# Turning the pair sums of a cross attention back to rows: a product that folds, or plain transposes and a VectorE addition

**Profiler page.** One profiled execution on the slowest core, in us unless ns is written; L12 is line 12 of the kernel. 1 busy time (PEld: TensorE's weight loads), 2 busy tenths in 40 slices (PEclk: granted clock), 3 DMA queues, 4 the chain that ended last, 5 costly groups with the idle time before them and its releaser, 6 DMA issues.

```text
span 91.3 us, 2679 instructions; the slowest of 8 cores (90.1 to 91.3 us)
## 1 busy us (share of the span) xinstructions
PE 81.6 (89%) x1073; PEld 49.6 (54%) x1073; DVE 67.3 (74%) x184; ACT 51.9 (57%) x116; POOL 22.7 (25%) x63
## 2 busy tenths in 40 slices
PE   5989599999999999789879999998999899988990
PEld 1315354374464789432336676665667586655470
DVE  5547899959969653599999999999999402267841
ACT  4025119930164224952587999999789959202850
POOL 6348799920000002601251601101010100003000
DMA  1879920568999998000000000000000000000001
GB/s 35 128 179 271 322 83 0 201 175 203 286 206 295 207 179 290 24 0 0 4 0 11 0 7 0 7 0 0 7 0 7 0 0 0 7 0 0 4 0 29
DMA packets 3308, 7.22 MB, mean 79 GB/s; under 512 B 480, under 2 KB 1504, under 8 KB 3296
## 3 DMA queue, kind: packets, MB, share of 16 engines
q1 hardware_dynamic: 2720, 5.82, 24.3%
q10 hardware_dynamic: 576, 1.24, 5.8%
HBM read 5.76 MB, written 1.30 MB: 77 GB/s over the span
## 4 chain that ended last, share of the span: by engine, by line
PE 61%; DVE 21%; ACT 5%; issue 5%; DMA 3%; POOL 2%; DVEq 0%; POOLq 0%
PE p_y L911 13%; DVE set_max L1357 10%; PE p_sc L859 10%; PE p_mx L839 4%; PE p_mx L608 4%; PE p_mx L571 3%; ACT k_part L1052 3%; DMA xin<-in_x 3%; PE p_mx L922 2%; PE p_mx L629 2%; POOL rstd L459 1%; ACT probs L1154 1%; PE p_mx L652 1%; PE p_sc L1014 1%; PE p_sc L849 1%
## 5 line engine op out<-in xcount | busy, mean ns | idle before, releaser
L1357 DVE TENSOR_REDUCE set_max<-p_mx 128x2 f32<-128x802 f32 x32 | 30.2, 987 | 0.9 <-PE p_mx L839 0.5
L1154 ACT ACTIVATE probs<-p_sc 128x512 f32<-128x512 f32 x48 | 26.8, 595 | 3.5 <-PE p_sc L859 2.6
L859 PE MATMUL p_sc<-Qm,Kx 64*128 64x128 bf16 (+1 forms) x208 | 13.9, 219 | 1.1 <-ACT probs L1154 0.9
L911 PE MATMUL p_y<-probs,Vx 128*32 128x128 f32 (+1 forms) x392 | 14.3, 270 | 0.0
L839 PE MATMUL p_mx<-Kx,Qx 64*128 64x401 bf16 x64 | 11.9, 334 | 1.4 <-DVE set_max L1357 0.6
L859 PEld LDWEIGHTS p_sc<-Qm,Kx 64*128 64x128 bf16 (+1 forms) x208 | 8.5, 94 | 7.0 <-ACT probs L1154 3.4
L911 PEld LDWEIGHTS p_y<-probs,Vx 128*32 128x32 f32 (+1 forms) x392 | 9.4, 109 | 2.6 <-ACT probs L1154 0.9
L525 POOL CAST q_terms<-xmax 128x2 bf16<-128x2 f32 x8 | 1.5, 192 | 26.7 <-DVE xmax L1363 26.7
L1052 ACT ACTIVATE k_part<-p_mx,col 128x1024 bf16<-128x1024 f32 (+1 forms) x6 | 5.2, 928 | 3.7 <-PE p_mx L571 3.6
L551 PE MATMUL p_mx<-warm 128*128 128x512 bf16 x14 | 5.7, 553 | 1.0 <-DVE warm L1218 1.0
L1277 DVE CUSTOM_DVE_ANT_0 raw<-p_mx,penalty 128x256 f32<-128x256 f32 x16 | 5.7, 420 | 0.9 <-PE p_mx L608 0.9
(11 more groups left out here) (266 smaller groups left out, 157.0 us busy)
## 6 DMA issues: line engine op xcount, KB each, us to landing
scr_k<-k_part SPq DMA_DIRECT2D x3, 400.2 KB, 2.7
Kx<-scr_k ACTq DMA_DIRECT2D x3, 400.2 KB, 8.7
Kx<-scr_k SPq DMA_DIRECT2D x3, 400.2 KB, 10.1
w<-in_w_all SPq DMA_DIRECT2D x1, 960.0 KB, 11.5
ctx_sb<-in_ctxT SPq DMA_DIRECT2D x1, 512.0 KB, 8.2
mask<-in_masks SPq DMA_DIRECT2D x1, 358.0 KB, 6.0
rowb<-in_row_bias SPq DMA_DIRECT2D x1, 324.0 KB, 8.9
ctx_sb<-in_ctxT SPq DMA_DIRECT2D x1, 288.5 KB, 8.5
```

The lines of the kernel that those rows point to most:

```text
L859: return pe.matmul(sc_bank(unit(n, s))[0:keys, c0:c0 + OWN], Kx[rows, p, c * P:c * P + keys], Qm[rows, p, :], start=True, stop=True)
L911: mm = pe.matmul(y_bank[part][tile0:tile0 + VCOLS, y0 + q0:y0 + q0 + width], Vx[0:rows, v0:v0 + VCOLS], probs[0:rows, (2 * n + s) % PROBS, ...
L1154: nc.scalar.activation(probs[0:rows, e + s, 0:width], sc_bank(unit(n, s))[0:rows, 0:width], ACT.Exp).then_inc(bank_done, 1)
L1357: nc.vector.tensor_reduce(set_max[:, p % 2, :, u:u + 1], p_mx[:, 2 - 2 * (idx % 2):4 - 2 * (idx % 2), 0:PIECE], AX.X, ALU.max).then_inc(se ...
```

**Timings so far.**

| | us |
|---|---|
| median of three runs | 93.63 |
| lowest and highest | 92.66, 94.83 |
| the profiled execution's own time | 93.08 |
| its span on the slowest core (others 90.1 to 90.9) | 91.3 |
| TensorE busy | 81.6 (89%) |
| VectorE busy | 67.3 (74%) |
| ScalarE busy | 51.9 (57%) |
| chain that ended last, share of TensorE | 61% |
| chain that ended last, share of VectorE | 21% |

**Task.**

```python
x = x + _L0_attn_ref(_layernorm(x), ...)
...
q = proj(Q, Wq, bq)                       # Q = layernorm(x), 16 heads of 8
k = proj(K, Wk, bk)                       # K = V = context, 1601 rows
v = proj(V, Wv, bv)
scores = jnp.einsum('bhqd,bhkd->bhqk', q, k) / np.sqrt(Dk)
attn = jax.nn.softmax(scores, axis=-1)
out = jnp.einsum('bhqk,bhkd->bhqd', attn, v)
out = out.transpose(0, 2, 1, 3).reshape(B, -1, D)
x = x + (jnp.einsum('bsd,de->bse', out, Wo.T) + bo)
...
x = x + _L0_ffn_ref(_layernorm(x), ...)   # router, 8 routed and 2 shared experts
```

**Change tried.** The finished pairs (parts 0 and 1) were turned by a product with a constant matrix `fold`, which gave 32 columns a pair and added the two parities in the same step. Now each pair is turned by a transpose against the identity, 128 columns a pair, into two banks (`pairs_bank`); VectorE copies the even parity to `ysum`, adds the odd one, and then divides as before, once for each part. The turns of part 0 stand later in TensorE's program, behind the scores of the last pair's third step. The denominators of the last pair come from a product of their own (`p_den`), ahead of the product that brings its centred projection. Of the early pairs' two projections, the centred one (`early_bank[1]`) is made first, and the plain one after the last pair's centred product; VectorE adds them to `x1b` in two separate operations (`add_early`). GpSimd no longer builds `fold`. Context lines are cut.

```diff
@@ -96,7 +96,6 @@
 Y_PARTS = [range(0, NP // 2), range(NP // 2, NP - 1), range(NP - 1, NP)]
-FOLD = 16
 KBANKS = [(k0, min(BANK, S - k0)) for k0 in range(0, S, BANK)]
@@ -257,7 +256,7 @@
         yT = sb("yT", [P, NP, OWN])
-        fold = sb("fold", [P, 2, FOLD])
+        ysum = sb("ysum", [P, 2 * LAST, D + 1])
@@ -300,15 +299,16 @@
         hT_bank = {n: bank for n, bank in zip(BLOCK_ORDER, (p_y, p_s0, p_s1, p_mx[:, 1], p_mx[:, 3]))}
-        p_early = p_y[:, OWN:OWN + 2 * C]
-        y_rows = p_mx[:, 1, 0:H * FOLD]
+        early_bank = [p_mx[:, 2, 0:C], p_y[:, OWN:OWN + C]]
+        pairs_bank = [p_mx[:, 1], p_mx[:, 2]]
+        p_den = p_mx[:, 1, 0:2]
...
         ctx_in = [sem(f"ctx_in{i}") for i in range(len(KHALVES))]
-        const_step, fold_step, ident_ready, consts_ready, cols_ready = (
-            sem(n) for n in ("const_step", "fold_step", "ident_ready", "consts_ready", "cols_ready"))
+        const_step, ident_ready, consts_ready, cols_ready = (
+            sem(n) for n in ("const_step", "ident_ready", "consts_ready", "cols_ready"))
         warm_ready, kx_cleared, terms_cleared, pads_ready = (
@@ -346,7 +346,7 @@
         bank_made, bank_done, summed = sem("bank_made"), sem("bank_done"), sem("summed")
-        yT_kept, xy_made = sem("yT_kept"), sem("xy_made")
+        yT_kept, xy_made, xy_summed, den_made = (sem(n) for n in ("yT_kept", "xy_made", "xy_summed", "den_made"))
         wo_step, wo_ready, late_ready = (sem(n) for n in ("wo_step", "wo_ready", "late_ready"))
@@ -493,12 +493,6 @@
-            nc.gpsimd.memset(fold[:], 0.0).then_inc(fold_step, 1)
-            for i in range(PARITY):
-                pool.wait_ge(fold_step, i + 1)
-                nc.gpsimd.affine_select(out=fold[:], in_=fold[:], compare_op=ALU.not_equal, fill=1.0,
-                                        base=-2 * VCOLS * i, pattern=[[-VCOLS, 2], [-1, FOLD]],
-                                        channel_multiplier=1).then_inc(fold_step, 1)
             nc.gpsimd.memset(logits[:, E_RT:], HUGE).then_inc(pads_ready, 1)
@@ -786,11 +780,11 @@
-            def turn_rows(k, width):
-                pe.wait_ge(yrow_ready[k], 1)
+            def turn_rows(k, width, parts):
+                pe.wait_ge(yrow_ready[k], parts)
                 pe.transpose(p_y[0:width, 0:OWN], yrow[k][:, 0:width], ident[:]).then_inc(ycT_made[k], 1)
-            turn_rows("s", C)
+            turn_rows("s", C, 1)
             cross_values(0, slice(3, 4))
@@ -913,14 +907,12 @@
-            def fold_sums(part):
-
-                pe.wait_ge(fold_step, 1 + PARITY)
+            def turn_pairs(part):
+
                 pe.wait_ge(set_taken, NP * SETS)
                 pe.wait_ge(yT_kept, part + 1)
-                for p in Y_PARTS[part]:
-                    mm = pe.matmul(y_rows[:, 2 * p * FOLD:2 * (p + 1) * FOLD], yT[:, p, :],
-                                   fold[:].rearrange("p s c -> p (s c)"), start=True, stop=True)
+                for i, p in enumerate(Y_PARTS[part]):
+                    mm = pe.transpose(pairs_bank[part][:, i * P:(i + 1) * P], yT[:, p, :], ident[:])
                 mm.then_inc(xy_made, 1)
@@ -964,27 +956,29 @@
                 elif i == 2 and p != Y_PARTS[1][0]:
+                    if p == LAST:
+                        turn_pairs(0)
                     sums(n - 2)
...
                     keep_warm(p_y[:, :], 2)
-                if n == STEPS * LAST:
-                    fold_sums(0)
-            fold_sums(1)
+            turn_pairs(1)
             sums(len(PLAN) - 3)
             sums(len(PLAN) - 2)
-            turn_rows("x", EARLY_C)
+            turn_rows("x", EARLY_C, 2)
             sums(len(PLAN) - 1)
...
             pe.wait_ge(ycT_kept["x"], 1)
-            pe.matmul(p_early[:, 0:C], ycT["x"][0:EARLY_C, :], w[0:EARLY_C, W_XO:W_XO + C], start=True, stop=True)
-            pe.matmul(p_early[:, C:2 * C], ycT["x"][0:EARLY_C, :], wo_c[0:EARLY_C, :], start=True,
+            pe.matmul(early_bank[1], ycT["x"][0:EARLY_C, :], wo_c[0:EARLY_C, :], start=True,
                       stop=True).then_inc(proj_made["x"], 1)
...
             pe.wait_ge(yT_kept, 3)
-            pe.matmul(p_s0[:, 0:2 * C + 2], yT[:, LAST, :], w_late_c[:], start=True, stop=True).then_inc(z_made, 1)
+            pe.matmul(p_den, yT[:, LAST, :], w_late_c[:, 2 * C:], start=True, stop=True).then_inc(den_made, 1)
+            pe.matmul(p_s0[:, 0:2 * C], yT[:, LAST, :], w_late_c[:, 0:2 * C], start=True, stop=True).then_inc(z_made, 1)
+            pe.matmul(early_bank[0], ycT["x"][0:EARLY_C, :], w[0:EARLY_C, W_XO:W_XO + C], start=True,
+                      stop=True).then_inc(proj_made["x"], 1)
             pe.matmul(p_s1[:, 0:2 * C], yT[:, LAST, :], w_late[:], start=True, stop=True).then_inc(z_made, 1)
@@ -995,12 +989,12 @@
             pe.matmul(p_h1[:], x2cT[:], w[:, W_1:W_1 + NB_RT * P], start=True, stop=True).then_inc(h1_made, 1)
+            pe.wait_ge(x2_early_ready, 2)
             for i in range(2):
...
             order = BLOCK_ORDER
-            pe.wait_ge(x2_early_ready, 1)
             pe.wait_ge(x2_step, 3)
@@ -1381,18 +1375,36 @@
+            def norm_pairs(part):
+
+                pairs = Y_PARTS[part]
+                h0, h1 = 2 * pairs[0], 2 * (pairs[-1] + 1)
+                even, odd = (pairs_bank[part][:, 0:len(pairs) * P].rearrange(
+                    "p (g i s c) -> p g i s c", i=PARITY, s=2, c=VCOLS)[:, :, i, :, 0:D + 1] for i in range(PARITY))
+                both = ysum[:, h0:h1].rearrange("p (g s) c -> p g s c", s=2)
+                dve.wait_ge(xy_made, part + 1)
+                nc.vector.tensor_copy(both, even).then_inc(xy_summed, 1)
+                dve.wait_ge(xy_summed, 2 * part + 1)
+                nc.vector.tensor_tensor(both, both, odd, ALU.add).then_inc(xy_summed, 1)
+                dve.wait_ge(xy_summed, 2 * part + 2)
+                norm_sums("x", ysum[:], h0, h1)
+
             keep_sums(1)
-            dve.wait_ge(xy_made, 2)
-            norm_sums("x", y_rows.rearrange("p (h c) -> p h c", c=FOLD), 0, 2 * LAST)
+            norm_pairs(0)
+            norm_pairs(1)
+
+            def add_early(part):
+                nc.vector.tensor_tensor(x2_early[:, part], early_bank[part], x1b[:, part], ALU.add).then_inc(x2_early_ready, 1)
+
             dve.wait_ge(x1b_step, 3)
             dve.wait_ge(proj_made["x"], 1)
-            nc.vector.tensor_tensor(x2_early[:].rearrange("p i n -> p (i n)"), p_early,
-                                    x1b[:].rearrange("p i n -> p (i n)"), ALU.add).then_inc(x2_early_ready, 1)
-
-            dve.wait_ge(z_made, 1)
-            nc.vector.reciprocal(den_last[:], p_s0[:, 2 * C:2 * C + 2]).then_inc(z_den, 1)
+            add_early(1)
+
+            dve.wait_ge(den_made, 1)
+            nc.vector.reciprocal(den_last[:], p_den).then_inc(z_den, 1)
             dve.wait_ge(z_den, 1)
             dve.wait_ge(x2_early_ready, 1)
+            dve.wait_ge(z_made, 1)
@@ -1406,6 +1418,9 @@
                                            var3[:]).then_inc(var3_ready, 1)
+            dve.wait_ge(proj_made["x"], 2)
+            add_early(0)
+            dve.wait_ge(x2_early_ready, 2)
             dve.wait_ge(z_made, 2)
```

**Outcome.** Run time went down by 1.5%.

| | before | after |
|---|---|---|
| median of 20 runs, us | 93.66 | 93.71 |
| lowest | 92.44 | 91.47 |
| ratio, 95% interval | | 0.985 (0.980 to 0.990) |
| span of the profiled core | 91.3 | 90.1 |
| last pair's row product to last addition, all eight cores | 17.31 to 17.34 | 16.51 to 16.53 |

The account below looks back on a forecast made before the run. TensorE was taken to bound the last 18 us, where the change acts. The terms 0.7 + 0.1 - 0.15 + 0.3 made about 1.0 us less, so 92.6 us, with a range of 91.7 to 93.6 us.

Parts of the forecast that it names:

- Turns 0.7 us less on TensorE: Last pair's chain: folds hold it 1.01 and 0.79 us; seven transposes at 0.16 us cost about 1.1 us, 0.7 us less.
- ScalarE starts earlier, worth only 0.1 us: Last pair's second step: scores first end ScalarE's 0.95 us idle, but only some 0.1 us of exponential waiting leaves the chain.
- VectorE's two more operations for each part, 0.1 to 0.2 us more: Before the turn back: part 1's four operations take 1.1 to 1.2 us against 1.01 us of sums, adding 0.1 to 0.2 us.
- The new order of products at the end, 0.3 us less: Behind the turn back: plain projection (0.46 us) and half the 0.42 us addition leave, denominators' product adds 0.25 us; 0.3 us less.
- The late addition falls into VectorE's idle time: At the end: the late addition of 0.3 us falls into time in which VectorE waits for TensorE.
- The way to the other side: Strongest contrary case: all eight VectorE operations stand ahead of the turn back at 0.3 us or more, giving 93.9 us.

**Why the prediction was right, and where a term was wrong.**

The main cause is TensorE's time in the turns. Each finished pair of heads was turned by a float32 product, which the trace shows as two matmuls with two weight loads; the transpose is one of each. Seven pairs took 1.01 + 0.79 = 1.80 us before and 0.58 + 0.48 = 1.06 us after, on the chain that sets the end. Two runs show it: with the transposes and VectorE's addition alone the stretch from the last pair's row product to the last addition fell from 17.32 to 16.67 us, and with the whole change kept but each turn made by a product with the identity it was 17.40 us.

The forecast was 1.0 us less, 92.6 us. The ratio of 0.985 (0.980 to 0.990) makes it 1.4 us (0.9 to 1.9) and 92.2 us, the executions with all cores at full clock make it 0.9 us, and the stretch that the change touches fell by 0.80 us. The mechanism was right in its largest term. That the total came out as near as it did is partly luck: the forecast's terms sum to 0.95 us and the measured ones to 0.81 us, one term was 0.26 us too large, the other three were 0.02 to 0.07 us too careful, and something ahead of the stretch that no term stood for gave the rest. Point by point:

- *Turns 0.7 us less on TensorE.* Measured 0.74 us in the kernel after. The price of 0.16 us for a transpose was read from one in the tail, and in a row they took 0.145 to 0.16 us.
- *ScalarE starts earlier, worth only 0.1 us.* Measured 0.12 us with the order changed alone, although all of ScalarE's idle 0.95 us went. TensorE was busy with the folds while ScalarE stood idle; only the last full exponentials had reached the chain, for 0.61 us, and with the order changed 0.57 us of TensorE's own sums stand in their place.
- *VectorE's two more operations for each part, 0.1 to 0.2 us more.* Measured 0.08 us (with the transposes and VectorE's addition alone TensorE's turns took 0.73 us less and the stretch 0.65 us less), in a form that was not forecast. VectorE's four operations on part 1 (pairs 4 to 6) were done 0.05 us before TensorE's sums, from 76.83 to 77.76 us, since each took 0.19 to 0.21 us and not the 0.27 us of the larger ones before. Most of what was lost is the loading of weights ahead: the turn back took 0.34 us on the chain where it had taken 0.27 us. The Trainium skill, "VectorE: DVE Perf Modes", in its section on the TRN2 errata, says that operations that read from SBUF pay a fixed extra latency per instruction. This trace agrees: a multiplication of 48 elements a partition took 0.21 us and one of 128 elements (`hid`) 0.29 us, so most of a small operation does not depend on its length.
- *The new order of products at the end, 0.3 us less.* This is the term that was mis-sized: the whole gain is 0.04 us. The forecast took 0.46 us, the time of the early pairs' plain projection, as what leaves the path. But that time belongs to whichever projection comes first: the centred one, put first, took the same 0.46 us. What left was the second projection at 0.24 us. The denominators' own product, forecast at 0.25 us from no row, took 0.17 us of that. And before, VectorE's addition (0.42 us) and reciprocal (0.12 us) stood on the chain, with the last pair's product running beside them; now they are short and off it, but the product itself ends last and puts 0.55 us there. So 0.46 + 0.24 and then 0.66 us to the addition of the last pair's part became 0.46 + 0.17 + 0.55 and then 0.14 us: 1.36 and 1.32 us.
- *The late addition falls into VectorE's idle time.* It did: VectorE waited 0.49 us for the logits' product before and 0.17 us after, and the logits started 0.80 us earlier in the stretch, as all else.
- *The way to the other side*, that all eight of VectorE's operations would end up in series ahead of the turn back, did not come: those on part 0 (pairs 0 to 3) ran from 75.61 to 76.60 us, and VectorE then waited 0.23 us for part 1's turns.

The parts that were run alone or beside each other account for the stretch: 0.65 us by the transposes with VectorE's addition, 0.12 us by the order, and 0.04 us by the new end, which is 0.81 us of 0.80. Outside the stretch something is left: the time with all cores at full clock fell by 0.9 us, and the median span of all cores at full clock by 1.0 to 1.1 us (90.5 or 90.6 to 89.5 us, the latter from other runs). This 0.1 to 0.3 us lies ahead of the stretch and was not tied to any part. With GpSimd's dropped work put back the stretch was the same 16.51 us, the ratio 0.980 (0.972 to 0.989) and the median span 89.7 us from 25 cores, so this work is neither shown as the source nor excluded. Nor need the change be the source: the first 70 us vary by 0.8 to 1.2 us between the cores of one execution (the row product started between 70.5 and 71.7 us before, 70.5 and 71.3 us after), and the median span less the stretch is 73.0 to 73.3 us in all eight kernels, with this work and without it. That was not tested further.

**What to carry to other kernels.**

In float32 a turn by a transpose cost TensorE little more than half of a turn by a product: 1.06 us for seven pairs, against 1.80 us with 32 output columns and 1.95 us with 128. It pays to let an engine with idle time do the arithmetic that the product did in passing. An engine's idle gap is worth only what of it reaches the chain: 0.95 us of idle was worth 0.12 us here. When a product is taken off a path, price it by the later ones in its row, since whichever came first here took 0.46 us on the chain and the second 0.24 us; and ask what runs beside it and ends last afterwards.

**What was not expected of the hardware.**

- A float32 matmul with 32 output columns was hardly cheaper than one with 128: the folds took 0.126 us each (1.01 us for eight), the products with the identity 0.136 us (1.09 us for eight), and a transpose of 128 columns 0.145 us (0.58 us for four). The Trainium skill, "TensorE: Matmul & The Clock Gate", section "Terms", gives the transpose mode as four times faster for float32. The runs here show 1.95 against 1.06 us for seven turns in place in this kernel, a factor of 1.8, and the measurement decides.
- A product of two columns on the denominators took 0.17 us on the chain, against 0.55 us for the 256 columns behind it: splitting a product is not free.
- With the end's products moved alone, VectorE stood for 0.17 us between the router's logits and the search for the largest, which reads them, on all eight cores of that kernel; on all cores of the seven others it stood for 0.02 to 0.04 us. It cost 0.09 us on the path, more than that edit gained, and its cause is open, so a small edit has to be read where it acts and not only at the end.
